# Gathered tiles moved from GpSimd's indirect DMAs to single-row DMAs of SyncE and ScalarE in an edge convolution

### Which function is being tuned?

```python
h = relu(layernorm(x))
x_i, x_j = h[dst], h[src]
feat = concat([x_i, x_j - x_i])                    # 128 channels an edge
m = relu(feat @ W1 + b1) @ W2 + b2                 # 64 channels an edge
out = x + where(isneginf(segment_max(m, dst)), 0, segment_max(m, dst))
```

### What does the change do?

The tile before the last is fetched row by row in every fourth chunk instead of every eighth, and also in the last three chunks of the first ring (18, 19 and 20), whose rows SyncE fetches before the chunk loop. In the loop SyncE fetches 20 rows and ScalarE 12 rows of it in each chunk, up to eight chunks ahead. The row numbers are loaded earlier, VectorE shifts them left by 8 bits once a tile, and a row is addressed as 256 bytes at that byte offset, so that the engine needs no multiplication. The registers of a chunk's rows are loaded with one call.

```diff
--- before.py
+++ after.py
@@ -7,6 +7,7 @@
 BF16 = mybir.dt.bfloat16
 FP16 = mybir.dt.float16
 I32 = mybir.dt.int32
+U8 = mybir.dt.uint8
 ALU = mybir.AluOpType
 ACT = mybir.ActivationFunctionType
 AX_X = mybir.AxisListType.X
@@ -73,16 +74,27 @@
     def picks_below(c):
         return max(0, min(c, CHUNKS) - FIRST_PICK)
 
-    HELP_EVERY, HELP_SEMS = 8, 8
-    HELP_FROM = 24
-    HELP_ROWS = P // HELP_EVERY
-    assert HELP_FROM > RING and HELP_ROWS * HELP_EVERY == P and HELP_ROWS % 4 == 0
+    HELP_EVERY, HELP_SEMS = 4, 8
+    HELP_FROM, HELP_AHEAD = 24, 8
+    EARLY = 3
+    SP_ROWS, ACT_ROWS = 20, 12
+    ROW_RING = 6
+    SHIFT_AHEAD = HELP_AHEAD + 5
+    ROW_BYTES = C * 4
+    assert HELP_FROM > RING and (SP_ROWS + ACT_ROWS) * HELP_EVERY == P
+    assert SP_ROWS % 4 == 0 and ACT_ROWS % 4 == 0 and ROW_BYTES == 1 << 8
+
+    def helped_late(c):
+        return HELP_FROM <= c < CHUNKS and (c - HELP_FROM) % HELP_EVERY == 0
 
     def helped(c):
-        return HELP_FROM <= c < CHUNKS and (c - HELP_FROM) % HELP_EVERY == 0
+        return RING - EARLY <= c < RING or helped_late(c)
 
     def help_number(c):
-        return (c - HELP_FROM) // HELP_EVERY
+        return c - (RING - EARLY) if c < RING else EARLY + (c - HELP_FROM) // HELP_EVERY
+
+    def helped_chunk(n):
+        return RING - EARLY + n if n < EARLY else HELP_FROM + (n - EARLY) * HELP_EVERY
 
     def gathered_tiles(c):
         if c == CHUNKS:
@@ -182,7 +194,7 @@
         carry = sb("carry", [C, P])
         carry_cap = sb("carry_cap", [C, P])
         head = sb("head", [P, C])
-        row_idx = sb("row_idx", [1, 2, P], I32)
+        row_at = sb("row_at", [1, ROW_RING, P], I32)
         head_new = sb("head_new", [P, C])
 
         first_dst = sb("first_dst", [P, 1], I32)
@@ -258,6 +270,7 @@
         a_loaded = [sem(f"a_loaded{s}") for s in range(AE_RING)]
         carry_set = sem("carry_set")
         row_idx_loaded = [sem(f"row_idx_loaded{s}") for s in range(2)]
+        row_shifted = sem("row_shifted")
         rows_helped = [sem(f"rows_helped{s}") for s in range(HELP_SEMS)]
         keep_ready = sem("keep_ready")
         z_ready = sem("z_ready")
@@ -303,6 +316,7 @@
         dst_lanes = dst.rearrange("(p t) -> p t", p=P)
         dst_blocks = dst.rearrange("(b k) -> b k", k=BLOCK)
         a_lanes = a_edges.rearrange("(p t) c -> p (t c)", p=P)
+        b_bytes = b_table.bitcast(U8).rearrange("(o n) c -> o (n c)", o=1)
         state_lanes = states.rearrange("(p t) c -> p (t c)", p=P)
 
         ROW_PARTS = ((0, SPRAY), (SPRAY, NP))
@@ -316,6 +330,12 @@
 
         def groups(tiles):
             return [(g, min(GROUP, tiles - g * GROUP)) for g in range((tiles + GROUP - 1) // GROUP)]
+
+        def fetch_row(eng, reg, p, d):
+
+            at_byte = bass.RuntimeValue.of_register_unchecked(reg, min_val=0, max_val=(N - 1) * ROW_BYTES)
+            return eng.dma_start(rows[p:p + 1, d % RING, (CHUNK - 2) * C:(CHUNK - 1) * C].bitcast(U8),
+                                 b_bytes[:, bass.ds(at_byte, ROW_BYTES)])
 
         block = ctx.enter_context(nc.Block())
 
@@ -341,6 +361,16 @@
                 load_src(q)
             sp.dma_start(dst_all[:, 1:], dst_lanes).then_inc(dst_loaded, 16)
 
+            def load_row_idx(d):
+
+                t = d * CHUNK + CHUNK - 2
+                n = help_number(d)
+                sp.dma_start(row_at[0:1, n % ROW_RING, :], src_lanes[:, t:t + 1].rearrange("p o -> o p"),
+                             allow_slow_non_contiguous=True).then_inc(row_idx_loaded[n % 2], 16)
+
+            for n in range(EARLY + 2):
+                load_row_idx(helped_chunk(n))
+
 
             sp.wait_ge(zero_row_set, 1)
             for z in range(ZEROS):
@@ -348,35 +378,26 @@
                     sp.wait_ge(zeros_stored[z % ZQ], 16 * (z // ZQ))
                 sp.dma_start(a_lanes[:, z * ZW:(z + 1) * ZW], zero_rows).then_inc(zeros_stored[z % ZQ], 16)
 
+            row_regs = [sp.alloc_register(f"row{k}") for k in range(SP_ROWS)]
+
+            def help_rows(d, top, count):
+
+                n = help_number(d)
+                sp.wait_ge(row_shifted, n + 1)
+                if d >= RING:
+                    sp.wait_ge(z_turned, (d - RING + 1) * GROUPS)
+                sp.load(row_regs[0:count], row_at[0:1, n % ROW_RING, top:top + count])
+                for p in range(top, top + count):
+                    fetch_row(sp, row_regs[p - top], p, d).then_inc(rows_helped[n % HELP_SEMS], 16)
+
             for s in range(ZQ):
                 sp.wait_ge(zeros_stored[s], 16 * ZEROS // ZQ)
+            sp.wait_ge(b_stored, 32 * PIECES)
+            for n in range(EARLY):
+                for top in range(0, P, 16):
+                    help_rows(helped_chunk(n), top, 16)
             sp.wait_ge(a_scattered, 16 * NJ)
             sp.wait_ge(page_part, PAGES * PARTS)
-
-            row_regs = [sp.alloc_register(f"row{k}") for k in range(4)]
-
-            def load_row_idx(d):
-
-                t = d * CHUNK + CHUNK - 2
-                n = help_number(d)
-                sp.dma_start(row_idx[0:1, n % 2, :], src_lanes[:, t:t + 1].rearrange("p o -> o p"),
-                             allow_slow_non_contiguous=True).then_inc(row_idx_loaded[n % 2], 16)
-
-            def help_chunk(d, part):
-
-                n = help_number(d)
-                if part == 0:
-                    sp.wait_ge(row_idx_loaded[n % 2], 16 * (n // 2 + 1))
-                    sp.wait_ge(z_turned, (d - RING + 1) * GROUPS)
-                for p in range(part * HELP_ROWS, (part + 1) * HELP_ROWS):
-                    if p % 4 == 0:
-                        sp.load(row_regs, row_idx[0:1, n % 2, p:p + 4])
-                    node = sp.snap(row_regs[p % 4], min_val=0, max_val=N - 1)
-                    sp.dma_start(rows[p:p + 1, d % RING, (CHUNK - 2) * C:(CHUNK - 1) * C],
-                                 b_table[bass.ds(node, 1), :]).then_inc(rows_helped[n % HELP_SEMS], 16)
-
-            sp.wait_ge(b_stored, 32 * PIECES)
-            load_row_idx(HELP_FROM)
             for c in range(CHUNKS + 1):
                 if c % BATCHED == 1 and SRC_RING <= c // BATCHED + 2 < BATCHES:
                     q = c // BATCHED + 2
@@ -390,11 +411,12 @@
                 sp.dma_start(a_fill[:, c % AE_RING, 0:tiles * C],
                              a_lanes[:, c * W:c * W + tiles * C]).then_inc(a_loaded[c % AE_RING], 16)
                 part = (c - HELP_FROM) % HELP_EVERY
-                d = c + HELP_EVERY - part
-                if c >= HELP_FROM - HELP_EVERY and helped(d):
-                    help_chunk(d, part)
-                    if part == HELP_EVERY - 1 and helped(d + HELP_EVERY):
-                        load_row_idx(d + HELP_EVERY)
+                d = c + HELP_AHEAD - part
+                if helped_late(d) and d >= HELP_FROM:
+                    ahead = helped_chunk(help_number(d) + 2)
+                    if part == 0 and helped(ahead):
+                        load_row_idx(ahead)
+                    help_rows(d, part * SP_ROWS, SP_ROWS)
             sp.wait_ge(picked, picks_below(CHUNKS) + FREE)
             sp.wait_ge(head_stored, 16)
             for a, b in ROW_PARTS:
@@ -611,6 +633,17 @@
                                                 scale=octet_is[:, c % MARKS, o:o + 1])
                 last.then_inc(octet_masked, 1)
 
+            act_regs = [act.alloc_register(f"act_row{k}") for k in range(ACT_ROWS)]
+
+            def help_rows(d, part):
+
+                n = help_number(d)
+                top = SP_ROWS * HELP_EVERY + part * ACT_ROWS
+                act.wait_ge(row_shifted, n + 1)
+                act.load(act_regs, row_at[0:1, n % ROW_RING, top:top + ACT_ROWS])
+                for p in range(top, top + ACT_ROWS):
+                    fetch_row(act, act_regs[p - top], p, d).then_inc(rows_helped[n % HELP_SEMS], 16)
+
             def step(c, k, tiles=CHUNK):
                 if (c + FLAGS_AHEAD) % BATCHED == 0 and c >= BATCHED - FLAGS_AHEAD:
                     flags((c + FLAGS_AHEAD) // BATCHED)
@@ -625,6 +658,9 @@
                     last.then_inc(relu_done, 1)
                 if picks_in(c + CHOOSE_AHEAD):
                     mask(c + CHOOSE_AHEAD)
+                part = (c - HELP_FROM) % HELP_EVERY
+                if helped_late(c + HELP_AHEAD - part):
+                    help_rows(c + HELP_AHEAD - part, part)
                 act.wait_ge(max_step, c * CHUNK + tiles + 1)
                 act.dma_start(state_lanes[:, c * W:c * W + tiles * C], state[:, k % 2, 0:tiles * C]
                               ).then_inc(state_stored[k % 2], 16)
@@ -861,6 +897,15 @@
                                         ALU.subtract).then_inc(w1_ready, 1)
                 nc.vector.tensor_copy(w1_diag[half, h, 1, :], w1_raw[half, 1, :]).then_inc(w1_ready, 1)
             nc.vector.memset(a_rows[SPARE:, :, :], 0.0)
+
+            def shift_rows(n, count=1):
+
+                for m in range(max(n, n + count - 2), n + count):
```

(7 more changed lines are left out.)

### What does the profiler show before the change?

The page is one execution under the profiler, slowest core; times in us unless marked ns, Lnnn a source line. Parts: engine busy times, 40 slices in busy tenths (PEclk is TensorE's granted clock), DMA queues, the critical chain, the costliest instruction groups (busy, mean ns, idle before and its releaser), DMA issues.

```text
span 3943.7 us, 67318 instructions
## 1 busy us (share of the span) xinstructions
PE 3133.0 (79%) x16627; PEld 1717.1 (44%) x16627; DVE 2582.5 (65%) x7825; ACT 955.1 (24%) x3840; POOL 2963.9 (75%) x3103
## 2 busy tenths in 40 slices
PE   3100099999999999999988889898898898888820
PEld 2000055555555555555544444444444454444410
DVE  5210088788777777787777777777677777767731
ACT  4420022222222222222222222222222222222200
POOL 6777777777777777777777777777777777777766
PEclk8555599999999999999999999999999999999965
DMA  9994133333333333333333333333333333333332
GB/s 372 376 415 192 36 93 95 95 95 94 95 92 91 94 95 95 93 94 91 91 88 85 88 89 87 85 88 87 85 88 88 85 88 88 85 87 87 84 91 49
DMA packets 226373, 443.25 MB, mean 112 GB/s; under 512 B 76740, under 2 KB 81721, under 8 KB 215363
## 3 DMA queue, kind: packets, MB, share of 16 engines
q1 hardware_dynamic: 77508, 220.45, 17.0%
q0 software_dynamic: 100496, 106.38, 13.0%
q10 hardware_dynamic: 47977, 112.13, 7.6%
HBM read 220.98 MB, written 217.71 MB: 111 GB/s over the span
## 4 chain that ended last, share of the span: by engine, by line
POOL 42%; issue 19%; SPq 19%; DMA 9%; PE 9%; DVE 1%; ACT 0%; POOLq 0%; ACTq 0%; DVEq 0%
POOL rows L440 38%; SPq L375 10%; DMA a_edges<-rows 8%; PE ps_g L739 8%; SPq L373 5%; POOL a_rows L496 2%; POOL a_edges L463 2%; SPq L374 2%; PE ps_m L758 1%; SPq L390 1%; DMA row_idx<-in_src_dram 1%; PE ps_t L749 1%; DVE state L983 0%; DVE a_fill L952 0%; DMA a_fill<-a_edges 0%
## 5 line engine op out<-in xcount | busy, mean ns | idle before, releaser
L440 POOL DMA_INDIRECT rows<-b_table,src_idx x2780 | 2657.2, 956 | 847.7 <-issue 844.6
L739 PE MATMUL ps_g<-shared,dst_all 128*128 128x512 bf16 x11433 | 2578.1, 380 | 1.6 <-DVE dst_all L1012 1.4
L739 PEld LDWEIGHTS ps_g<-shared,dst_all 128*128 128x128 bf16 x11433 | 1106.1, 98 | 1222.5 <-issue 12.3
L952 DVE SCALAR_TENSOR_TENSOR a_fill<-a_fill,keep 128x64 f32<-128x64 f32 x3125 | 874.1, 280 | 352.3 <-DMA a_fill<-a_edges 329.4
L983 DVE SCALAR_TENSOR_TENSOR state<-state,keep,ps_m 128x64 f32<-128x64 f32 x3125 | 861.2, 276 | 110.3 <-PE ps_m L758 64.6
L600 ACT ACTIVATE dst_all<-ident_h,key_octet 128x128 f16<-128x128 f16 x309 | 123.6, 400 | 2233.3 <-DVE state L983 2232.6
L969 DVE TENSOR_TENSOR rows<-rows,a_fill 128x512 f32<-128x512 f32 x625 | 279.5, 488 | 521.2 <-DMA rows<-b_table,src_idx 520.9
L758 PE MATMUL ps_m<-w_diag,zt 128*128 128x128 f32 x3126 | 426.7, 284 | 225.0 <-ACT zt L622 220.7
L610 ACT ACTIVATE dst_all<-ps_g,dst_all 128x64 f32<-128x64 f32 x2472 | 539.2, 343 | 0.0
L758 PEld LDWEIGHTS ps_m<-w_diag,zt 128*128 128x128 f32 x3126 | 384.3, 193 | 342.8 <-ACT zt L622 326.3
L749 PE MATMUL ps_t<-ident,rows 128*128 128x128 f32 x1563 | 224.0, 274 | 224.9 <-DVE rows L969 224.9
(11 more groups left out here) (122 smaller groups left out, 441.3 us busy)
## 6 DMA issues: line engine op xcount, KB each, us to landing
a_edges<-rows SPq DMA_DIRECT2D x80, 1250.0 KB, 14.9
a_fill<-a_edges SPq DMA_DIRECT2D x312, 320.0 KB
states<-state ACTq DMA_DIRECT2D x312, 320.0 KB
rows<-b_table SPq DMA_DIRECT2D x4608, 0.2 KB
rows<-b_table,src_idx POOLq DMA_INDIRECT x2780, 2.5
a_fill<-b_table ACTq DMA_DIRECT2D x12, 256.0 KB, 8.8
shared<-in_x_dram SPq DMA_DIRECT2D x5, 560.0 KB
b_table<-shared ACTq DMA_DIRECT2D x5, 560.0 KB
```

The costliest lines, as they stand in the source:

```text
L440: nc.gpsimd.indirect_dma_start(out=rows[:, c % RING, t * C:(t + 1) * C], out_offset=None, in_=b_table, in_offset=at(src_idx[:, q % SRC_RIN ...
L739: last = nc.tensor.matmul(ps_g[:, half, :], key_is[:, half, g, :], table[:, g, t, :], start=(g, t) == (0, 0), stop=g == PAGES - 1)
L952: nc.vector.scalar_tensor_tensor(here, before, flag(c, 0, t), here, ALU.mult, ALU.add).then_inc(fill_step, 1)
```

### What were the times without the change?

| what | value |
|---|---|
| time, median of 3 runs | 3947.95 us (3947.58 to 3948.35) |
| span of the profiled execution | 3943.7 us |
| TensorE matmul busy | 3133.0 us (79%) |
| GpSimd busy | 2963.9 us (75%), 3,103 instructions |
| VectorE busy | 2582.5 us (65%) |
| ScalarE busy | 955.1 us (24%) |
| L440, gathers to `rows` | x2780, 2657.2 us busy, 956 ns each |
| L375, rows fetched by SyncE | x4608, 0.2 KB each |

### What happened to the run time?

Change in run time: -1.3%.

The changed kernel took 3896.24 us (median of 4, 3895.4 to 3898.39) beside 3947.76 us of the kernel before on the same chip: ratio 0.9871, interval 0.9857 to 0.9885. That is 51.5 us less, 45 to 56 us by the interval. On another chip the changed kernel took 3902.02 us and the kernel before 3959.04 us, ratio 0.9851 (0.9834 to 0.9867), 57 us less (53 to 66 us).

What follows compares the result with a forecast made beforehand. The prediction took GpSimd's gathers, one every 1.25 us, to bound the kernel. From 3,948 us it took 49 us for 39 gathers, giving 3,899 us, and added 3 us for the late start and index loads: 3,902 us, range 3,890 to 3,928 us.

Steps and rivals of the forecast that it cites:

- What sets the time: GpSimd's gathers, 1.25 us each and hardly ever waiting for a ring slot: 39 fewer take away 48.7 us.
- The busier loop: Chunk loop until about 1,800 us: chunks run faster than the gathers by eating their lead of 21 chunks.
- SyncE's and ScalarE's rows: Chunk loop: SyncE's twenty rows 9 to 9.5 us against GpSimd's 10.9; ScalarE's twelve about 5 us, where it waits for VectorE.
- The late start: Early rows before the chunk loop: first chunk starts 10 to 35 us later, costing GpSimd 0 to 6 us.
- the 3 us added: Start of the kernel: an allowance of 3 us for the later first chunk and the prologue's index loads.
- the sum of 3,899 us: Whole kernel: 3,948 us before, less 49 us for 39 gathers taken from GpSimd.
- The way to the other side: SyncE's chunk: wide load costs five narrow ones, rows stay 0.42 us; 11.7 us a chunk, about 4,250 us; slower 0.05.

### Why was the prediction right?

**What sets the time.** The prediction said that GpSimd's gathers, one every 1.25 us without a wait, set the time, and that 39 fewer take away 48.7 us. This is the main cause of the measured outcome: the number fell from 2,780 to 2,741, the last gather started 48.9 us earlier (3,738.16 instead of 3,787.05 us), and the time fell by 51.5 us (3,947.76 to 3,896.24 us; 45 to 56 us by the interval). Three kernels confirm it from different sides. With the new way of fetching (byte offsets, one wide register load, rows on both engines) but the old number of gathers nothing was won (ratio 1.0003, 0.9993 to 1.0013). With 2,744 gathers the time was 3,903.62 us with the row fetches and 3,905.74 us with the fetches taken out. And with 216 gathers fewer and no fetches it was 3,663.41 us, where TensorE's 9.70 us a chunk took over.

The number of gathers leaves a small rest. On the other chip the gain was 57 us (53 to 66 us by the interval), more than 39 gathers of 1.25 us. The mean of a gather moved between 954 and 962 ns from one profile to the next, which can make up to 22 us, but there is no profile of the kernel before from that chip, so the cause of this rest stays open.

**The busier loop was no bound.** The prediction read the stretch until 1,800 us, in which chunks pass faster than GpSimd gathers them, as the use of the lead of up to 21 chunks that the gathers have, and so as worth nothing. The chain of waits names SyncE there in the kernel before. Freeing SyncE (its wait for a free fill buffer rose from 493.1 to 2,212.4 us with 8 rows a chunk) left the time where it was. And in the changed kernel the loop did run faster, 515 instead of 505 transposes between 700 and 1,700 us, but the last gather came earlier only by what 39 gathers take.

**SyncE's and ScalarE's rows fit.** The prediction said 9 to 9.5 us a chunk on SyncE, less if the byte offset saves register work. It was 8.7 us: a row costs 0.32 instead of 0.42 us, and the load of 20 registers 1.37 us (four took 0.56 us), so that one wide load replaces 2.8 us. Part of this was luck. The 9 to 9.5 us had the wide load at about the price of a load of four, 0.8 us too little, and what made up for it was the 0.10 us a row that the byte offset saves, which the prediction named only as a possible extra. With the rows addressed by number and one wide load SyncE needed 10.68 us a chunk on average, and more than half of the gain was lost (ratio 0.9935).

The twelve rows of ScalarE ran from 1,213.89 us on, about 4.1 us, in a gap that ends at 1,221.37 us. In the timeline of ScalarE and its queue of the changed kernel (start us, us):

```profile
1213.89 0.48 ACTq L337 DMA_DIRECT2D rows<-b_table  x1
1214.06 0.76 ACT L632 ACTIVATE dst_all<-ps_g,dst_all 128x64 f32<-128x64 f32 x3
1214.45 3.56 ACTq L337 DMA_DIRECT2D rows<-b_table  x11
1221.37 0.36 ACTq L665 DMA_DIRECT2D states<-state  x1
```

The rows begin while the masks (L632) still run, and end 3.4 us before the states are stored.

**The late start.** The prediction said 10 to 35 us later and 0 to 6 us of cost. It was 21 us (the first transposes at 509.97 instead of 488.73 us) and cost nothing: GpSimd waited for a freed slot 3.4 us in all, 2.7 us before. With a fourth early tile the start came 54 us later still, GpSimd waited 44.7 us at once, and the time was 3,944.89 us (ratio 0.9955).

**The term that was a little off** is the 3 us added to the sum of 3,899 us for the late start and the index loads. Nothing in the runs asks for it; measured were 3,896 us. The gathers did start 1.8 us later (156.60 instead of 154.76 us), and the number of index loads ahead of the loop explains this only in part: with none of them the first gather started at 154.8 to 155.5 us, with two at 154.9 to 155.8 us, with five or six at 155.6 to 157.1 us. They cost 2 us at most.

**The way to the other side** was SyncE as the bound, by a wide load that costs as much as several narrow ones: 11.7 us a chunk and about 4,250 us. The load didn't do that here, but the danger was real. With 28 rows a chunk on SyncE, 11.81 us, the time was 4,263.58 us (ratio 1.076), and with 20 rows by the old instructions, 12.36 us a chunk, 4,419.76 us (ratio 1.1157), so the prediction's price for this case was too low as well. The bound for SyncE is also tighter than the prediction had it, which only compared it with GpSimd's 10.9 us: with the old row addresses alone SyncE needed 10.68 us a chunk and the time rose to 3,936.11 us (ratio 0.9935, where the kernel with new addresses and the same tiles had 0.9863). At that pace the loop never wins back the lead of the gathers that it starts behind, and GpSimd waits 32.1 us for the last states instead of 13.4 us. What SyncE may take a chunk is about 10.56 us by these numbers, an estimate, and not 10.9. With a tile of every third chunk fetched by rows it took 10.39 us, the loop caught up just before the end, and the time was 3,879.06 us (ratio 0.9794).

### What carries over to other kernels?

Where one engine issues without a pause from start to end, as GpSimd does here, price a change by the number of its instructions, and ask of every other engine only whether it stays below; a chain that names another engine in a stretch in which a buffer's lead is eaten names no bound of the kernel. "Below" is to be taken over the whole run: a stage that starts behind must be faster than the bound by as much as it has to catch up, and a start may be delayed for nothing only up to the lead's margin. When small DMAs are moved to a sequencer, count what goes with each of them, since the register work (0.10 us a row) and the loads (2.8 instead of 1.37 us a chunk) decided between 1.3% faster and 12% slower.

The Trainium skill, in Perfetto Trace Analysis, DMA Optimizations, says that balancing DMAs across the engines that can issue them may help where descriptor generation is the bottleneck. The trace agrees: GpSimd was busy 0.94 us of every 1.25 us with issuing gathers, and moving 39 of them away made the last one start 48.9 us earlier. In DMA: Bandwidth & Descriptors, Issuing engines are not separate DMA queues, the Trainium skill says that issuing from several engines only saves the time that the sequencer takes to start a DMA, which it calls usually small beside the DMA itself. Here that time was not small and was all there was to win: the DMA engines were 0.32 to 0.37 busy in each 100 us of the changed kernel's chunk loop (700 to 3,700 us), and the same gathers took the same time with and without 9,216 rows.

### What did the runs show of the hardware?

A register load by SyncE took 0.56 us for 4 registers, 0.69 us for 8, 1.37 us for 20, 1.59 us for 24 and 1.81 us for 28 (medians), so about 0.05 us a register on top of some 0.35 us. A 256-byte row by a byte offset in a register takes SyncE 0.32 us from one to the next, of which the DMA instruction is 0.228 us; by a row number it is 0.42 us. ScalarE needs 0.33 us a row, and can issue rows while its activations run. GpSimd's gather had a median of 0.94 to 0.95 us in every kernel, but means from 954 to 962 ns in the profiles, and over 2,700 gathers that is a difference of up to 22 us; what lengthens some of them stays open.
